# Tied output: the mixture made transposed, channel by channel on four 128x32 tiles, and the gates projected transposed with their bias in the sigmoid

## The edit

Gates are projected with the weights as the stationary operand and the tokens of all 8 positions streamed, 64 sequences at a time, so that the 256 gate features lie on partitions in two halves; the bias is then one value for each partition and goes into ScalarE's sigmoid, which reads the bank itself. The mixture uses each position's 128x32 values of one head as the stationary operand, on one of four column tiles, and streams the head's attention matrix; its result has features on partitions, and the product with the gates is what the output projection takes. VectorE's pass for the bias, the turns and ScalarE's moves after them are left out. The tile of the gates is held in one bank instead of two, the mixture in four instead of two, and the order of the pipeline is changed: the output follows the mixture by one chunk instead of two.

```diff
-                as_they_are = [(k.bg_row[:], w["attn_bg"].partition_broadcast(P)),
+                as_they_are = [(k.bg_col[:, 0:1], w["attn_bg"][0:P].unsqueeze(1)),
+                               (k.bg_col[:, 1:2], w["attn_bg"][P:2 * P].unsqueeze(1)),
...
+    UNITS = 4
     with ExitStack() as stack:
         t = Memory(nc, stack)
         v = [t.sb(f"v{i}", [P, CH, 256]) for i in range(2)]
-        gate = [t.sb(f"gate{i}", [P, CH, 256]) for i in range(2)]
-        gated = [t.sb(f"gated{i}", [P, CH, 256]) for i in range(2)]
-        gatedT = [[t.sb(f"gatedT{i}_{a}", [P, 4, P]) for a in range(4)] for i in range(2)]
+        gate = [t.sb(f"gate{i}", [P, 2, P, CH]) for i in range(2)]
+        gatedT = [t.sb(f"gatedT{i}", [P, 2, CH, P]) for i in range(2)]
...
         v_bank = t.ps("value_bank", [P, 2, 256])
-        g_bank = [t.ps(f"gate_bank{i}", [P, 2, 256]) for i in range(2)]
-        o_bank = [t.ps(f"o_bank{i}", [P, 2, CH, 32]) for i in range(2)]
-        t_bank, r_bank = t.ps("gt_bank", [P, 4, P]), t.ps("r_bank", [P, CH, 64])
+        g_bank = t.ps("gate_bank", [P, 64, CH])
+        o_bank = [t.ps(f"o_bank{i}", [P, CH // 2, P]) for i in range(UNITS)]
+        r_bank = t.ps("r_bank", [P, CH, 64])
...
+        z_tokens = zT[:].rearrange("p b l -> p (b l)").rearrange("p (t l) -> p t l", l=192)
...
-                def project_gates(n, a):
-                    wait(pe, gate_raw, 4 * n + a - 1)
-                    for i in range(2):
-                        for part in range(2):
-                            last = pe.matmul(g_bank[a % 2][:, i], zcols[:, n * CH + 2 * a + i, :], k.w_vg[:, part, 256:512],
-                                             start=(part == 0), stop=(part == 1))
+                def project_gates(n, q):
+                    half, side = q // 2, q % 2
+                    wait(pe, gate_ready, 4 * n + q)
+                    for part in range(2):
+                        last = pe.matmul(g_bank[:], k.w_vg[:, part, 256 + P * half:256 + P * half + P],
+                                         z_tokens[:, 64 * side:64 * side + 64, n * CH:n * CH + CH],
+                                         start=(part == 0), stop=(part == 1))
                     last.then_inc(g_mm, 1)
 
-                def mix(n, par, a):
+                def mix(n, par, unit):
+                    half, first = unit // 2, unit % 2 * (CH // 2)
                     pe.wait_ge(v_ready, 4 * n + 4)
-                    wait(pe, gated_ready, 4 * n + a - 1)
-                    for h in range(2):
-                        head = 2 * a + h
-                        last = pe.matmul(o_bank[a % 2][:, h], k.att_blocks[:, head],
-                                         v[par][:, :, 32 * head:32 * head + 32], start=True, stop=True)
+                    wait(pe, gated_ready, UNITS * (n - 1) + unit + 1)
+                    for i in range(CH // 2):
+                        for h in range(4):
+                            head = 4 * half + h
+                            last = pe.matmul(o_bank[unit][32 * h:32 * h + 32, i], v[par][:, first + i, 32 * head:32 * head + 32],
+                                             k.att_blocks[:, head], start=True, stop=True)
                     last.then_inc(mixed, 1)
 
-                def turn(n, par, a):
-                    pe.wait_ge(gated_ready, 4 * n + 4)
-                    wait(pe, moved, 4 * n + a)
-                    for i in range(2):
-                        for half in range(2):
-                            last = pe.transpose(t_bank[:, 2 * i + half],
-                                                gated[par][:, 2 * a + i, P * half:P * half + P], k.ident[:])
-                    last.then_inc(turned, 1)
-
                 def output(n, par):
 
-                    pe.wait_ge(moved, 4 * n + 4)
+                    pe.wait_ge(gated_ready, UNITS * n + UNITS)
                     wait(pe, added, n)
                     for i in range(CH):
                         for half in range(2):
                             for side in (slice(0, 64), slice(64, 128)):
-                                last = pe.matmul(r_bank[side, i], gatedT[par][i // 2][:, 2 * (i % 2) + half, side], k.attn_wo[:, half],
+                                last = pe.matmul(r_bank[side, i], gatedT[par][:, half, i, side], k.attn_wo[:, half],
                                                  start=(half == 0), stop=(half == 1))
...
                             project_values(n, a)
                             project_gates(n, a)
-                        if a == 0 and inside(n - 3):
-                            output(n - 3, 1 - par)
-                        if inside(n - 2):
-                            turn(n - 2, par, a)
-                        if inside(n - 1):
-                            mix(n - 1, 1 - par, a)
-                        if a % 2 == 0 and 3 <= n < 7:
-                            turn_experts(2 * (n - 3) + a // 2)
-                        if a == 1 and inside(n - 7):
-                            turn_normed(n - 7, 1 - par)
+                        if a < 2 and inside(n - 1):
+                            mix(n - 1, 1 - par, 2 * a)
+                            mix(n - 1, 1 - par, 2 * a + 1)
+                        if a == 2 and inside(n - 2):
+                            output(n - 2, par)
+                        if a == 3 and inside(n - 6):
+                            turn_normed(n - 6, par)
+                        if a < 3 and 3 <= n and 3 * (n - 3) + a < 8:
+                            turn_experts(3 * (n - 3) + a)
...
-                def open_gates(n, par, a):
-                    act.wait_ge(gate_raw, 4 * n + a + 1)
-                    g = gate[par][:, 2 * a:2 * a + 2]
-                    act.activation(g, g, ACT.Sigmoid).then_inc(gate_ready, 1)
-
-                def move(n, par, a):
-                    act.wait_ge(turned, 4 * n + a + 1)
-                    wait(act, out_mm, n - 1)
-                    act.activation(gatedT[par][a][:], t_bank[:], ACT.Copy).then_inc(moved, 1)
+                def open_gates(n, par, q):
+                    half, side = q // 2, q % 2
+                    act.wait_ge(g_mm, 4 * n + q + 1)
+                    wait(act, gated_ready, UNITS * (n - 2) + UNITS)
+                    act.activation(gate[par][:, half, 64 * side:64 * side + 64], g_bank[:], ACT.Sigmoid, bias=k.bg_col[:, half:half + 1],
+                                   scale=1.0 / 64).then_inc(gate_ready, 1)
...
-                        if inside(n - 2):
-                            move(n - 2, par, a)
-                        if inside(n):
                             open_gates(n, par, a)
-                        if a % 2 == 1 and 3 <= n < 7:
-                            move_experts(2 * (n - 3) + a // 2)
-                        if a == 2 and n >= CHUNKS + 3 and inside(n - 6):
-                            first_part(n - 6, par)
-                        if a == 2 and inside(n - 7):
+                        if a < 3 and 3 <= n and 3 * (n - 3) + a < 8:
+                            move_experts(3 * (n - 3) + a)
+                        if a == 0 and inside(n - 7):
                             move_normed(n - 7)
-                        if a == 3 and n < CHUNKS + 3 and inside(n - 6):
-                            first_part(n - 6, par)
+                        if a == 3 and inside(n - 5):
+                            first_part(n - 5, 1 - par)
...
-                def bias_gates(n, par, a):
-                    dve.wait_ge(g_mm, 4 * n + a + 1)
-                    wait(dve, gated_ready, 4 * (n - 2) + 4)
-                    dve.scalar_tensor_tensor(out=gate[par][:, 2 * a:2 * a + 2], in0=g_bank[a % 2][:], scalar=1.0 / 64,
-                                             in1=spread(k.bg_row[:], 1, 2), op0=ALU.mult, op1=ALU.add).then_inc(gate_raw, 1)
-
-                def multiply(n, par, a):
-                    dve.wait_ge(gate_ready, 4 * n + 4)
-                    wait(dve, turned, 4 * (n - 2) + 4)
-                    dve.wait_ge(mixed, 4 * n + a + 1)
-                    view = "p i (h c) -> p h i c"
-                    dve.tensor_tensor(gated[par][:, :, 64 * a:64 * a + 64].rearrange(view, h=2), o_bank[a % 2][:],
-                                      gate[par][:, :, 64 * a:64 * a + 64].rearrange(view, h=2), ALU.mult).then_inc(gated_ready, 1)
+                def multiply(n, par, unit):
+                    half, first = unit // 2, unit % 2 * (CH // 2)
+                    dve.wait_ge(gate_ready, 4 * n + 2 * half + 2)
+                    wait(dve, out_mm, n - 1)
+                    dve.wait_ge(mixed, UNITS * n + unit + 1)
+                    dve.tensor_tensor(gatedT[par][:, half, first:first + CH // 2], o_bank[unit][:],
+                                      gate[par][:, half].rearrange("p t i -> p i t")[:, first:first + CH // 2], ALU.mult).then_inc(gated_ready, 1)
...
                     for a in range(4):
-                        if inside(n):
-                            bias_gates(n, par, a)
```

(32 more changed lines are left out.)

## The program it belongs to

```python
h = local_attention(x)                          # tokens from a 4x4-patch attention
h = concatenate([h, txt], axis=1)               # 64 x 384 x 64, taken as 128 sequences x 192
mn = layernorm(h)                               # twice: the block's own and the attention's
v = (mn @ Wv).reshape(N, L, 8, 32)
g = sigmoid(mn @ Wg + bg).reshape(N, L, 8, 32)
att = softmax(einsum('slhc,tlhc->sth', q, k) * scale, axis=1)   # one matrix per head, tied over l
o = einsum('sth,tlhc->slhc', att, v) * g
h = h + o.reshape(N, L, 256) @ Wo + bo
h = h + expert_ffn(layernorm(h))
```

## The kernel as it stood

| | |
|---|---|
| median of 3 runs | 1451.27 us (1450.4 to 1451.6) |
| the profiled execution | 1450.93 us, span 1448.9 us |
| TensorE matmuls busy | 1340.0 us (92%) |
| VectorE busy | 1117.5 us (77%) |
| ScalarE busy | 1080.7 us (75%) |
| GpSimd busy | 806.6 us (56%) |
| matmuls of the output projection, first and last start | 1031.8 and 1288.5 us |

### Profiler output for the unedited kernel

One profiled execution on the slowest core, in us unless ns is written; L12 is line 12 of the kernel. 1 busy time (PEld: TensorE's weight loads), 2 busy tenths in 40 slices (PEclk: granted clock), 3 DMA queues, 4 the chain that ended last, 5 costly groups with the idle time before them and its releaser, 6 DMA issues. The chain is left out here.

```text
span 1448.9 us, 54557 instructions
## 1 busy us (share of the span) xinstructions
PE 1340.0 (92%) x20687; PEld 1208.2 (83%) x20687; DVE 1117.5 (77%) x2497; ACT 1080.7 (75%) x5823; POOL 806.6 (56%) x766
## 2 busy tenths in 40 slices
PE   4799999999999999999997788988999999969998
PEld 4699999999999999999997777887999999955665
DVE  3899999999999999999898576644677777764554
ACT  8889999999999999999995345543667767745554
POOL 4578888888888888888886524212800110022221
PEclk9999999999999999999999899999999999989999
DMA  7422222222222222222400050131000000003343
GB/s 216 161 89 90 90 90 90 89 90 90 90 90 90 90 90 90 89 90 90 152 9 2 0 119 2 45 134 48 14 31 31 2 31 31 31 30 77 89 96 88
DMA packets 83959, 107.37 MB, mean 74 GB/s; under 512 B 70467, under 2 KB 73539, under 8 KB 74563
## 3 DMA queue, kind: packets, MB, share of 16 engines
q1 hardware_dynamic: 83426, 101.99, 23.0%
q10 hardware_dynamic: 288, 2.10, 0.4%
HBM read 87.30 MB, written 18.87 MB: 73 GB/s over the span
## 5 line engine op out<-in xcount | busy, mean ns | idle before, releaser
L493 ACT ACTIVATE x_bank<-x_bank 128x64 f32<-128x64 f32 x2016 | 416.1, 268 | 35.7 <-PE x_bank L620 35.5
L493 ACT ACTIVATION_READ_ACCUMULATOR x_bank<-x_bank 128x1 f32 x2016 | 395.2, 219 | 0.0
L421 POOL TENSOR_TENSOR wv<-wv 128x1024 f32<-128x1024 f32 x189 | 275.7, 1459 | 29.7 <-DVE wv L884 19.8
L657 PE MATMUL k_bank<-w_k,pixel 128*128 128x128 f32 x1536 | 212.4, 287 | 7.0 <-DVE kq L836 7.0
L670 PE MATMUL v_bank<-w_v,pixel 128*128 128x128 f32 x1496 | 214.7, 287 | 3.1 <-DVE wv L884 0.2
L657 PEld LDWEIGHTS k_bank<-w_k,pixel 128*128 128x128 f32 x1536 | 195.2, 199 | 11.1 <-DVE kq L836 7.7
L884 DVE TENSOR_TENSOR wv<-v_bank,weight 128x512 f32<-128x512 f32 x251 | 169.8, 677 | 42.6 <-PE v_bank L670 37.2
L670 PEld LDWEIGHTS v_bank<-w_v,pixel 128*128 128x128 f32 x1496 | 191.6, 197 | 9.3 <-DVE wv L884 7.7
L836 DVE TENSOR_TENSOR kq<-k_bank,q 128x512 f32<-128x512 f32 x256 | 174.4, 681 | 2.2 <-ACT q L517 1.4
L1373 POOL TENSOR_TENSOR ffn_split<-ffn_normed,ffn_split 128x512 f16<-128x512 f32 x24 | 28.5, 1189 | 229.6 <-ACT ffn_split L1482 229.6
L844 DVE TENSOR_REDUCE l_bank<-kq 128x128 f32<-128x1024 f32 x128 | 155.8, 1217 | 0.0
(11 more groups left out here) (231 smaller groups left out, 2937.1 us busy)
## 6 DMA issues: line engine op xcount, KB each, us to landing
zT<-in_x SPq DMA_DIRECT2D x62, 1024.0 KB, 5.4
tokens_buffer<-h_scratch SPq DMA_DIRECT2D x1, 6144.0 KB, 18.5
h_scratch<-tokens_buffer SPq DMA_DIRECT2D x6, 1024.0 KB, 4.0
res<-h_scratch SPq DMA_DIRECT2D x32, 192.0 KB, 2.7
out<-final SPq DMA_DIRECT2D x32, 192.0 KB, 2.3
h_scratch<-tokens_buffer SPq DMA_DIRECT2D x2, 2048.0 KB, 16.0
zT<-in_x ACTq DMA_DIRECT2D x2, 1024.0 KB, 6.9
h_scratch<-in_txt SPq DMA_DIRECT2D x1, 2048.0 KB, 11.8
```

Source lines behind the costliest of these rows:

```text
L421: pool.tensor_tensor(s[:, 0:m], s[:, 0:m], s[:, m:2 * m], ALU.add).then_inc(agg_part, 1)
L493: last = act.activation(bank[:, n], bank[:, n], ACT.Square, accum_out=squares[slot % 2][:, group, img:img + 1])
L657: last = pe.matmul(k_bank[i % 2][:, j, :], patches(slot, half, i, j), k.w_k[:], start=True, stop=True)
```

## Measured

Run time went down by 1.6%.

| | before | after |
|---|---|---|
| median | 1450.84 us (1448.64 to 1451.6, 4 runs) | 1426.61 us (1426.01 to 1428.97, 4 runs) |
| span of the profiled execution | 1448.9 us | 1427.1 us |
| TensorE matmuls busy | 1340.0 us | 1318.0 us |
| VectorE busy | 1117.5 us | 1097.2 us |
| ScalarE busy | 1080.7 us | 1030.8 us |

The ratio is 0.9838, with a 95% interval of 0.9822 to 0.9853: 24 us less. The stage itself, in the last row, is 21.8 us shorter in the two profiles.

A forecast was written before the change was run, and what follows sets the result against it. The prediction took TensorE's work, 11.36 us a chunk, twenty-four times over, as the bound. A chunk loses 0.9 us, 24 x -0.9 = -22 us, and the end gives about 5 more: 1424 us, range 1408 to 1452.

The forecast's parts named there:

- TensorE sets the stage, ScalarE and VectorE are off the path: Steady part of the tied output: time follows TensorE's 11.36 us a chunk; what ScalarE and VectorE lose doesn't count.
- The old mixture and the turns go, 3.4 and 1.8 us a chunk: TensorE's chunk: removing the old mixture saves 3.4 us, removing the gated product's turns 1.8 us.
- The new mixture at 33 ns a record, 4.2 us a chunk: TensorE's chunk: 128 records on four 32-column tiles, slightly over three-fold overlap of about 0.11 us each, add 4.2 us.
- 0.1 us a chunk for the single gate bank and for the changes of tile shape: TensorE's chunk: the single gate bank and changes of tile shape together give back 0.1 us.
- The sum, -1.0 + 0.1 us a chunk: TensorE's chunk: -1.8 - 3.4 + 4.2 = -1.0 us, 0.1 us back; 24 x -0.9 = -22 us.
- One pipeline stage less brings 5 us at the end: End of the tied output: one pipeline stage less gives about 5 us more gain.
- The rival: only two column tiles overlap, and the kernel takes 1495 us: New mixture: 55 to 60 ns a record, 7.0 to 7.7 us; chunk grows about 2 us; slower by over 0.2%: 0.14.

## Looking back

### Why the prediction was right, and where its terms were off

The kernel went from 1450.84 to 1426.61 us, ratio 0.9838 (0.9822 to 0.9853). The main cause is TensorE's own work. It has no idle time in the steady part of the tied output before or after the change, and the change takes its chunk of eight positions from 11.36 to 10.38 us; for 24 chunks that is 23.5 us, of 24.2 between the medians. The distances between TensorE's starts add up to it: in a chunk the sixteen float32 transposes (1.80 us) and the old mixture (3.45) are gone, the new mixture takes 3.77, and the other distances grew by 0.50 in all. With sixteen such transposes a chunk put back on TensorE, which nobody waits for, the kernel took 1466.43 us, 39.8 us more than the changed one. What came in their place is a mixture that costs little more than the old one only because four column tiles overlap. With the same matmuls in another order, all of one tile before the next, the kernel took 1536.7 us.

Point by point:

- **TensorE sets the stage, ScalarE and VectorE are off the path.** Right in the steady part. With four ScalarE passes a chunk put back the kernel took 1429.18 us against 1426.61, ratios to before of 0.985 and 0.9838 with overlapping intervals. For VectorE no run shows it by itself; it is busy 22.39 of 30 us. At the start and at the end of the stage TensorE does wait for both, as told below.
- **The old mixture and the turns go, 3.4 and 1.8 us a chunk.** Right, as the transposes put back confirm (1.75 us a chunk).
- **The new mixture at 33 ns a record, 4.2 us a chunk.** The mechanism was right, the size too high. In the new mixture four tiles start 6 to 7 ns apart and each takes a record every 109 ns, so a record costs 27 ns and the 128 of a chunk 3.5 us; with the cost of leaving the tiles it is 2 x 1.88 = 3.76 us. The estimate took the overlap from the pixels' 64x64 tiles, slightly over three-fold; it is four-fold. It also divided the rows' durations, 2.09 and 1.19 us, where the starts are 2.02 and 1.12 us apart; that is a small error, and the main one is the overlap.
- **0.1 us a chunk for the single gate bank and for the changes of tile shape.** This was mis-sized. The old chunk changes shape twice (into the output and out of it), the new one six times. With two more transposes and four more changes of shape a chunk, the kernel took 1445.31 us, 18.7 more; after the transposes' own time a change costs 0.14 to 0.15 us. The changed kernel pays for its four additional ones in the longer distances around its mixtures: 0.09 us more from the gate projection to the mixture, 0.13 from the mixture's last group of records to the values, and 0.08 from those values to the gates, which is 0.30 for each of the two mixture blocks, 0.6 us a chunk. A further 0.10 us a chunk is the single gate bank: after the short turn of the normalised rows, values to gates take 0.57 us, where they took 0.47 in the same place with two banks; the sigmoid that empties the bank ends at 1131.31 us and the gates start at 1131.37. With a sigmoid 0.5 us longer, this distance grew to 1.05 us. Together this is near 0.7 us, not 0.1.
- **The sum, -1.0 + 0.1 us a chunk.** The chunk fell by 0.98 us. The mixture came out 0.7 us cheaper (3.5 instead of 4.2), the changes of shape and the gate bank 0.6 us dearer; the two misses cancel.
- **One pipeline stage less brings 5 us at the end.** This step failed, and the prediction gave no row for the 5 us. The whole stage is 21.8 us shorter in the profiles, less than the 23.5 of 24 steady chunks. The profiled execution of the changed kernel, 1428.97 us, is the slowest of its four, 2.4 us above the median; but by the medians too the gain is 24.2 us, only 0.7 more than the chunks. The starts of the output projections divide the stage. From the first values to the fifth output it takes 69.3 us instead of 71.9, 2.7 less where five steady chunks would give 4.9. The sixteen chunks after it are 15.1 us shorter. From the 21st output to the first matmul of the feed-forward it takes 40.9 us instead of 45.0, 4.1 less where three chunks would give 2.9. So the end gave about 1 us, and the start lost 2.

The start, before (first line) and after (second; busy us of TensorE's matmuls first, the granted clock third from the end):

```profile
1006.80:1078.75 71.95, 70.56 (x697) 64.41 (x697) 43.94 (x86) 48.48 (x86) 36.48 (x8) 0.96 0.15 45
1006.20:1075.47 69.27, 66.78 (x1218) 48.61 (x1218) 36.01 (x67) 37.07 (x63) 37.38 (x9) 0.93 0.15 48
```

TensorE is idle there for 2.5 us instead of 1.4, and the granted clock is lower, 0.93 of full speed instead of 0.96. After the change 0.9 us of the idle time stands behind the first sigmoid. Most of the rest is one short wait in a chunk, for ScalarE to empty the only value bank, as long as no turn of the normalised rows stands between the gates and the next values. What the waits and the clock each took was not separated. One of these waits:

```profile
1045.62 0.69 PE L1385 MATMUL value_bank<-w_vg,zT 128*128 128x256 f16 x4 [0.31 <-ACT v L1458]
```

The timeline of the changed kernel shows the last chunk (rows left out are marked):

```profile
1259.61 2.09 PE L1416 MATMUL r_bank<-attn_wo,gatedT 128*64 128x64 f32 x64
...
1263.24 1.07 DVE L1507 TENSOR_TENSOR gatedT<-o_bank,gate 128x512 f32<-128x512 f32 x1
...
1264.23 0.68 DVE L1513 TENSOR_TENSOR tokens_buffer<-tokens_buffer,r_bank 128x512 f32<-128x512 f32 x1
...
1265.06 3.41 PE L1416 MATMUL r_bank<-attn_wo,gatedT 128*64 128x64 f32 x64 [2.81 <-DVE tokens_buffer L1513]
```

Busy times in 3 us of that last output, with the granted clock (0.50), and then the last output before the change:

```profile
1265.00:1268.00 3.00, 2.94 (x56) 2.97 (x57) 2.12 (x6) 0.63 (x1) 0.11 (x1) 0.50 0.00 0
```

```profile
1286.70 2.08 PE L1420 MATMUL r_bank<-attn_wo,gatedT 128*64 128x64 f32 x64 [0.69 <-ACT gatedT L1473]
```

The last mixture's matmuls are over before 1260 us, but VectorE's four products take 1.1 us each with steps of the normalisation between them, and then comes the addition that frees the output's bank. TensorE sits idle for 2.81 us, and the output that follows takes 3.41 us where the one before it took 2.09: nearly all of it ran at the lower of the two clock levels, 1.2 GHz. Before the change the last output waited 0.69 us and took 2.08. The kernel with the gates stored so that the product reads them contiguously, where a product takes 0.69 us, shows what each of the two cost:

```profile
1277.50 2.08 PE L1416 MATMUL r_bank<-attn_wo,gatedT 128*64 128x64 f32 x64 [1.78 <-DVE tokens_buffer L1513]
```

There TensorE waits 1.78 us and the clock stays at full speed through that output. The last two outputs start 4.4 us apart instead of 5.45, and from the last one to the feed-forward it is 16.7 us instead of 17.9. So the slower products took about 1.0 us of the end and the lower clock about 1.2.

- **The rival: only two column tiles overlap, and the kernel takes 1495 us.** It did not happen. Two tiles in turn do give 55 ns a record, as the rival said, but the two passes of one float32 matmul don't hold up the other tiles' matmuls: with all four in turn it is 27 ns.

### What to carry to other kernels

Where TensorE has no idle time, count its records: replacing a transpose behind a matmul by a product made in the wanted orientation is worth the transpose's time, if the small stationary tiles are rotated so that all four column tiles work at once. The inner loop must go over tiles; with the loop over positions inside, the same matmuls took 4.26 us instead of 1.88. Count the changes of tile shape as well, at about 0.15 us each here, and before making an intermediate's layout suit one engine, look at what the strided side will cost on the other and whether a single bank hangs on it.

### What the runs showed of the hardware that was not expected

- **TensorE started matmuls out of program order across column tiles.** With one tile's matmuls issued in a block, the next tile's began 6 ns after the fifth record of the first tile, while that tile still had work waiting, and records of a later line started 0.1 to 0.3 us before those of an earlier one. Blocks of eight records on a tile therefore average 67 ns a record and not 109.
- **A stride of 8 float32 elements (32 bytes) in VectorE's second operand took its 128x512 product from 0.69 to 1.09 us**, and with contiguous gates it was 0.69 us again. The Trainium skill, page "SBUF — State Buffer", section Specifications (TRN2), says that SBUF has lines of 16 bytes, with a penalty for each cross to a new one. The trace agrees for this 32-byte stride: 1.09 us against 0.69.
- **ScalarE's sigmoid took 1.19 us instead of 0.69 when it wrote its 512 elements with a stride of 128**; there the kernel took 11.6 us more in all, because TensorE waits for the one gate bank that the sigmoid empties.
